# Gates grouped as batches 0-1 and 2-7, the second gate chain inside the first attention batch, and the second expert layer in slot-major form

## The edit

The gates are grouped as batches 0-1 (rows 0-15 and 64-79 of a bank) and 2-7 (rows 0-47 and 64-111). The first group's gate chain moves between the norms of batches 5 and 6, the second group's first part ahead of `kv(0)` and its main part behind `h1(0)`. The head means of batches 2-4 go behind the last norm, those of 5-7 behind `kv(0)`; the matching centring on GpSimd moves with them. Biases are loaded ahead of batch 3. The square root and reciprocal of the expert norms become Ln and Exp on ScalarE. The second expert layer puts each pair of experts on 32 PSUM partitions, by slot, per batch, so that the copies and the transposes fall away.

```diff
-    GB = NB // 2
-    GH = GB * H
+    GB0 = (0, 2)
+    GBN = (2, NB - 2)
+    GH = H * GBN[1]
+    GR = (H * GBN[0], GH)
+    FO = 64
+    GW = FO + GH
...
-        HSZ = QZ[:, 0].rearrange("p r c k i -> p (r c k i)").rearrange("p (e q n) -> p e q n", e=EP, q=2)
+        HSZ = QZ[:, 0].rearrange("p r c k i -> p (r c k i)").rearrange("p (b e m) -> p b e m", b=NB, e=EP)
...
             load(0)
             sp.dma_start(WW[0:H, :], Wi_w).then_inc(w_in, 16)
             sp.dma_start(WW[H:2 * H, :], Wf_w).then_inc(w_in, 16)
+            load(1)
             sp.dma_start(B1L[:], b1.rearrange("(p q) h -> p (q h)", q=2)).then_inc(w_in, 16)
-            load(1)
+            load(2)
+            sp.wait_ge(bg_zero, 1)
+            for s in range(GBN[1]):
+                for g, v in ((0, Wi_b), (1, Wf_b)):
+                    sp.dma_start(BG[g * FO + H * s:g * FO + H * s + H, 0:1], v.unsqueeze(1)).then_inc(bias_in, 16)
+            load(3)
             sp.dma_start(MU[:], mu.rearrange("(k p) e s -> p k (e s)", p=P)).then_inc(mu_in, 16)
-            for b in range(2, NB):
+            for b in range(4, NB):
                 load(b)
...
             for b in range(NB):
-                if b % GB == 0:
-                    sp.wait_ge(split, 4 * (b // GB + 1))
+                g = 0 if b < GB0[1] else 1
+                if b == GB0[g]:
+                    sp.wait_ge(split, 4 * (g + 1))
...
+            for b in range(2, 5):
+                centre(b)
             ev(0)
             ev(1)
+            for b in range(5, NB):
+                centre(b)
...
-            softplus(1)
             decay(0, 0, 4)
+            softplus(1)
+            act.wait_ge(mu_max, 1)
+            act.activation(MUN[:], MUN[:], ACT.Ln).then_inc(mu_ln, 1)
+            act.wait_ge(mu_ln, 1)
+            act.activation(MUN[:], MUN[:], ACT.Exp, scale=-0.5).then_inc(mu_rs, 1)
             for b in range(NB):
+                if b == 1:
+                    token_rows(1)
...
                 for q in range(2):
                     rows = slice(q * HID, q * HID + HID)
-                    act.activation(HSZ[rows, 4 * h:4 * h + 4, q, :], HPB[rows, 4 * h:4 * h + 4, :],
+                    act.activation(HSZ[rows, :, 4 * h:4 * h + 4, q * S:q * S + S].rearrange("p b e s -> p e b s"),
+                                   HPB[rows, 4 * h:4 * h + 4, :].rearrange("p e (b s) -> p e b s", b=NB),
                                    ACT.Gelu).then_inc(hid_sb, 1)
...
             rows_transposes(0)
-            args(0, 0, 4)
+            args(0, 0, 2)
+            gates(NB - 1)
+            args(0, 2, 4)
             scores(0, 0, 0)
...
-            for k in range(DC):
-                for p in range(EP):
-                    if k == 0 and p % 4 == 0:
-                        pe.wait_ge(hid_sb, 2 * (p // 4) + 2)
-                    mm = pe.matmul(PS[:, (2 + 4 * k + p // 2) % 8, (p % 2) * 2 * P:(p % 2 + 1) * 2 * P],
-                                   W2[:, p, k * P:(k + 1) * P], HSZ[:, p].rearrange("p q n -> p (q n)"),
-                                   start=True, stop=True)
-                    if p % 4 == 3:
-                        mm.then_inc(so_ps, 1)
-            pe.wait_ge(soa_sb, 4)
-            pe.wait_ge(sov_sb, 4)
-
-            def soT(b):
+            def slot_out(b):
...
                 for k in range(EC):
-                    for c in range(DC):
-                        tr = pe.transpose(PS[:, 2 + b % 2, k * D + c * P:k * D + (c + 1) * P],
-                                          SOT[:, c, b, k * EPC:(k + 1) * EPC, :].rearrange("p e s -> p (e s)"), ident[:])
-                tr.then_inc(soT_ps, 1)
+                    for j in range(4):
+                        p = 4 * k + j
+                        if b == 0 and j == 0:
+                            pe.wait_ge(hid_sb, 2 * k + 2)
+                        mm = pe.matmul(PS[32 * j:32 * j + 32, 2 + b % 2, k * D:(k + 1) * D], HSZ[:, b, p, :], W2[:, p, :],
+                                       start=True, stop=True)
+                mm.then_inc(so_ps, 1)
...
-            for b in range(NB):
-                norm(b)
-                if b == 0:
-                    weights()
-                if b + 2 < NB:
-                    stats(b + 2)
+            norm(0)
+            weights()
+            norm(1)
+            stats(2)
+            stats(3)
+            norm(2)
+            head_means(0)
+            norm(3)
+            stats(4)
+            gate_rows_a(0)
+            head_means(1)
+            norm(4)
+            stats(5)
+            norm(5)
+            gate_rows_b(0)
+            stats(6)
+            norm(6)
+            stats(7)
+            norm(7)
+            token_cols(0)
+            dve.wait_ge(mu_sum, 1)
+            dve.tensor_scalar(MUN[:], PS[:, 4, 0:ES], NORM_FLOOR_SQ, None, ALU.max).then_inc(mu_max, 1)
+            for b in range(2, 5):
                 head_means(b)
-                if b == 2:
-                    dve.wait_ge(mu_sum, 1)
-                    dve.tensor_scalar(MUN[:], PS[:, 3, 0:ES], NORM_FLOOR_SQ, None, ALU.max).then_inc(mu_max, 1)
-                if b == GB + 1:
-                    gate_rows_a(0)
-            gate_rows_b(0)
-            token_cols(0)
-            gate_rows_a(1)
-            gate_rows_b(1)
...
+            gate_rows_a(1)
             kv(0)
+            for b in range(5, NB):
+                head_means(b)
             cmul(0, 0)
             cmul(0, 1)
             for b in range(NB):
...
                     h1(b)
-                if b == 2:
+                if b == 0:
+                    gate_rows_b(1)
+                if b == 1:
                     token_cols(1)
...
-            for k in range(DC):
-                dve.wait_ge(so_ps, 2 * k + 2)
-                for g in range(2, 4):
-                    dve.tensor_copy(SOT[:, k, :, 4 * g:4 * g + 4, :].rearrange("p b e s -> p e b s"),
-                                    PS[:, (2 + 4 * k + g) % 8, :].rearrange("p (e b s) -> p e b s", e=4, b=NB)).then_inc(sov_sb, 1)
```

More of the change, by code:

```diff
@@ L102, in xattn_ffn @@
         SCL = sb("SCL", [P, 1])
[L103 removed]
+        BG = sb("BG", [GW, 1])
         WW = sb("WW", [2 * H, 3 * D])
         WTA = sb("WTA", [P, 6, 2 * H])
[L106 removed]
         B1L = sb("B1L", [EP, P])
@@ L118, in xattn_ffn @@
         JNK = sb("JNK", [P, D])
-        GT = sb("GT", [2 * GH, SEQ])
-        FA = JNK[0:2 * GH]
+        GT = sb("GT", [GW, SEQ])
+        FA = JNK[0:GW]
         LS = sb("LS", [GH, SEQ])
@@ L132, in xattn_ffn @@
         HB = sb("HB", [P, 2, NC, H, V1])
+        WZ = HB[:].rearrange("p u c h v -> p (u c h v)")[:, 0:4 * (GH - H + 2 * FO)].rearrange("p (k w) -> p k w", k=4)
         SQ = sb("SQ", [P, NC, H, HD])
@@ L165, in xattn_ffn @@
         mu_max = sem("mu_max")
-        mu_sqrt = sem("mu_sqrt")
+        mu_ln = sem("mu_ln")
+        mu_rs = sem("mu_rs")
         mu_step = sem("mu_step")
@@ L180, in xattn_ffn @@
         wz_zero = sem("wz_zero")
+        bg_zero = sem("bg_zero")
         hs_zero = sem("hs_zero")
@@ L373, in _ @@
                 pool.tensor_tensor(RS[:, t:t + NC], LV[:, t:t + NC], neghalf[:, 0:NC], ALU.pow).then_inc(ln_rs, 1)
-                if b == 0:
+                if b == 1:
                     pool.memset(QZ[:, 0], 0.0).then_inc(qz_zero, 1)
+                if b == 2:
+                    pool.memset(GROW[:].bitcast(F32), 1.0).then_inc(rows_one, 1)
+                if b == 3:
+                    pool.memset(QZ[:, 1], 0.0).then_inc(qz_zero, 1)
+                    centre(0)
+                if b == 4:
                     pool.wait_ge(mu_in, 16)
                     pool.tensor_tensor(MUQ, MU[:], MU[:], ALU.mult).then_inc(musq, 1)
[L379 to L382, removed]
+                    centre(1)
                 if b == 5:
                     masks()
-                if b >= 1:
-                    centre(b - 1)
-            centre(NB - 1)
             def ev(b):
-                if b % GB == 0:
-                    pool.wait_ge(rowsT_sb, b // GB + 1)
+                if b in GB0:
+                    pool.wait_ge(rowsT_sb, GB0.index(b) + 1)
                 if b >= 2:
@@ L447, in qk_copy @@
                 act.copy(QKT[:, t].rearrange("p k n -> p (k n)"), PS[:, t % 2, :]).then_inc(qk_sb, 1)
[L448 to L453, removed]
             def softplus(g):
+                f = slice(FO, FO + GR[g])
                 act.wait_ge(row_step, 8 * g + 2)
-                act.activation(FA[GH:], FA[GH:], ACT.Exp).then_inc(sig_e, 1)
+                act.activation(FA[f], FA[f], ACT.Exp).then_inc(sig_e, 1)
                 act.wait_ge(sig_e, g + 1)
-                act.activation(FA[GH:], FA[GH:], ACT.Ln, bias=ones[GH:2 * GH, 0:1]).then_inc(sig_l, 1)
+                act.activation(FA[f], FA[f], ACT.Ln, bias=ones[f, 0:1]).then_inc(sig_l, 1)
             def token_rows(g):
+                r = slice(0, GR[g])
                 act.wait_ge(row_step, 8 * g + 8)
@@ L466, in token_rows @@
                     act.wait_ge(rowsT_ps, 1)
```

(110 more changed lines are left out.)

42 lines of the change are left out of this document (17 added, 25 removed).

## The computation

```python
def _L0_xattn_ref(q, k, v, Wi_w, Wi_b, Wf_w, Wf_b, gn_w, gn_b):      # 8 batches, 256 tokens, dim 256, 8 heads
    gate_in = jnp.concatenate([q, k, v], axis=-1)
    itilde = jnp.einsum('bsd,hd->bhs', gate_in, Wi_w) + Wi_b[None, :, None]
    ftilde = jnp.einsum('bsd,hd->bhs', gate_in, Wf_w) + Wf_b[None, :, None]
    csum = jnp.cumsum(jax.nn.log_sigmoid(ftilde), axis=-1)
    Dtilde = jnp.where(tril, csum[..., :, None] - csum[..., None, :], -inf) + itilde[..., None, :]
    max_d = jnp.max(Dtilde, axis=-1, keepdims=True)
    Ctilde = jnp.einsum('bhid,bhjd->bhij', qh, kh) * jnp.exp(Dtilde - max_d) / TAU
    maxit = jnp.maximum(jnp.abs(jnp.sum(Ctilde, -1, keepdims=True)), jnp.exp(-max_d))
    Htilde = jnp.einsum('bhij,bhjd->bhid', Ctilde, vh) / (maxit + 1e-06)
    ...  # norm over each head, times gn_w, plus gn_b

def _L0_ffn_ref(x, ln_gamma, ln_beta, mu, scale, w1, b1, w2, b2):    # 16 experts x 16 slots, hidden 64
    logits = jnp.einsum('bnd,des->bnes', l2norm(layernorm(x)) * scale, l2norm(mu))
    dispatch, combine = softmax over tokens, softmax over slots
    slot_in = jnp.einsum('bnd,bnes->besd', xn, dispatch)
    h = gelu(jnp.einsum('besd,edh->besh', slot_in, w1) + b1[None, :, None, :])
    slot_out = jnp.einsum('besh,ehd->besd', h, w2) + b2[None, :, None, :]
    out = jnp.einsum('besd,bnes->bnd', slot_out, combine)

x = x + _L0_xattn_ref(_layernorm(x), ctx_1024, ctx_1024, ...)
x = x + _L0_ffn_ref(_layernorm(x), ...)
```

## Where the time went without the edit

| what | value |
|---|---|
| median of 3 runs | 234.95 us (234.28 to 237.01) |
| the profiled execution | 234.55 us, span 232.8 us |
| busy: TensorE / VectorE / ScalarE / GpSimd | 204.4 / 162.8 / 92.9 / 89.0 us |
| chain that ended last, share of span | PE 56%, DVE 25%, POOL 6%, issue 4%, DMA 3% |
| one batch of the attention loop (68.70 to 80.70 us) | 12.00 us, TensorE busy 12.00, VectorE 5.64, clock 1.00 |
| the batch after it (80.70 to 92.70 us) | 12.00 us, TensorE busy 12.00, VectorE 9.06, clock 1.00 |
| combine stage of the experts (212.5 to 229.3 us) | 16.8 us, TensorE busy 16.71, VectorE 10.32, clock 1.00 |

### Its profile

How to read it: one execution, slowest core, us unless ns; L and a number is a source line. 1 busy time by engine, 2 the same in 40 slices (tenths; PEclk the granted TensorE clock), 3 DMA queues, 4 the chain that set the end, 5 groups by cost and what they waited for, 6 DMA issues and landing times.

```text
span 232.8 us, 3458 instructions
## 1 busy us (share of the span) xinstructions
PE 204.4 (88%) x1139; PEld 154.4 (66%) x1139; DVE 162.8 (70%) x393; ACT 92.9 (40%) x227; POOL 89.0 (38%) x118
## 2 busy tenths in 40 slices
PE   0479996698999999999999999886989997896993
PEld 0356663454777777767777778665879885785882
DVE  2699898613235495999998998999996582225673
ACT  2244395621134323223242424597578662621000
POOL 7689873301004327090656564747351000000000
PEclk9999999558999999999999999999799999999999
DMA  4994898000102020202020000100000000000334
GB/s 143 289 338 97 86 195 174 10 0 22 32 0 52 0 54 1 51 1 52 1 48 3 3 0 24 25 0 1 0 3 0 0 0 3 0 0 4 116 109 135
DMA packets 16609, 12.07 MB, mean 52 GB/s; under 512 B 6072, under 2 KB 16576, under 8 KB 16592
## 3 DMA queue, kind: packets, MB, share of 16 engines
q1 hardware_dynamic: 16592, 11.86, 20.4%
HBM read 7.39 MB, written 2.10 MB: 41 GB/s over the span
## 4 chain that ended last, share of the span: by engine, by line
PE 56%; DVE 25%; POOL 6%; issue 4%; DMA 3%; SPq 3%; ACT 2%; DVEq 0%; POOLq 0%
PE PS L683 11%; PE PS L717 10%; PE PS L669 8%; PE PS L874 6%; PE PS L786 4%; PE PS L665 4%; PE PS L851 3%; PE PS L742 2%; DMA X<-in_x 2%; DVE Q L920 2%; POOL VE L331 2%; DVE VM L906 1%; PE PS L864 1%; DVE NRM L1057 1%; DVE VM L903 1%
## 5 line engine op out<-in xcount | busy, mean ns | idle before, releaser
L683 PE MATMUL PS<-QZ,QKT 128*128 128x512 f32 x64 | 36.9, 669 | 0.0
L669 PEld LDWEIGHTS PS<-MROW,GROW 4*128 4x128 f32 x128 | 18.2, 201 | 13.0 <-issue 13.0
L665 PE MATMUL PS<-late,identr 128*128 128x512 f32 x32 | 21.1, 658 | 4.0 <-DMA GROW<-GHL 4.0
L403 POOL TENSOR_TENSOR SM<-SM,neghalf 128x16 f32<-128x16 f32 x8 | 23.9, 2992 | 0.7
L669 PE MATMUL PS<-MROW,GROW 4*128 4x128 f32 x128 | 22.8, 301 | 0.0
L487 ACT ACTIVATE C<-PS 128x512 f32<-128x512 f32 x16 | 9.5, 596 | 33.1 <-PE PS L669 33.1
L487 ACT ACTIVATE D<-PS 128x512 f32<-128x512 f32 x16 | 9.6, 597 | 24.5 <-PE PS L669 24.5
L401 POOL TENSOR_SCALAR SM<-SM 128x16 f32<-128x16 f32 x8 | 2.3, 288 | 44.3 <-DVE SM L1047 44.3
L717 PE MATMUL PS<-VE,D 128*128 128x33 f32 x128 | 17.2, 279 | 0.8 <-DVE D L1006 0.8
L717 PE MATMUL PS<-VE,C 128*128 128x33 f32 x128 | 16.8, 278 | 0.2 <-DVE C L1006 0.2
L717 PEld LDWEIGHTS PS<-VE,D 128*128 128x128 f32 x128 | 15.5, 191 | 2.0 <-DVE D L1006 1.0
(11 more groups left out here) (157 smaller groups left out, 456.5 us busy)
## 6 DMA issues: line engine op xcount, KB each, us to landing
X<-in_x SPq DMA_DIRECT2D x8, 256.0 KB, 5.3
C<-in_ctx SPq DMA_DIRECT2D x16, 128.0 KB, 4.4
QZ<-QKT SPq DMA_DIRECT2D x32, 64.0 KB, 2.0
W<-in_L_ffn_w SPq DMA_DIRECT2D x4, 512.0 KB, 8.4
out<-QKT SPq DMA_DIRECT2D x8, 256.0 KB, 2.1
MU<-in_L_ffn_mu SPq DMA_DIRECT2D x1, 256.0 KB, 4.2
MROW<-MHL SPq DMA_DIRECT2D x16, 8.0 KB
GROW<-GHL SPq DMA_DIRECT2D x16, 8.0 KB
```

The lines of the kernel that those rows point to most:

```text
L403: pool.tensor_tensor(SM[:, u, 8], SM[:, u, 7], neghalf[:], ALU.pow).then_inc(gn_rs, 1)
L665: pe.matmul(PS[:, 4 + k % 2, :].rearrange("p (j i) -> p j i", j=4), identr[:], late[:].unsqueeze(1).to_broadcast([P, 4, P]), start=True, s ...
L669: mm = pe.matmul(PS[:, 4 + k % 2, j * P:(j + 1) * P], GROW[RB * (b % 2):RB * (b % 2) + 4, h, c * P:(c + 1) * P], MROW[RB * (b % 2):RB * (b ...
L683: pe.matmul(PS[:, 2 * c + hh, :], QKT[:, NC * b + c, DC + hh, :], QZ[:, b % 2, :, c, hh, :], start=True, stop=True).then_inc(s_ps, 1)
```

## Forecast, written ahead of the run

The prediction took VectorE's gate chains, which TensorE waits for, and TensorE's clock as deciding. Attention ends about 10 us later (2.7 + 8 + 4 - 4.5), experts return 4.5: 235 + 10 - 4.5, about 240.5 us, range 233.5 to 247.

## On the chip

New time over old: 1.100, so slower.

The changed kernel took 264.71 us (median of 4 executions, 258.68 to 271.59), the kernel before 234.81 us. The ratio of the comparable executions is 1.100 (95% interval 1.088 to 1.112): slower. One thing is needed to read the numbers: executions of the changed kernel and of its variants differ by how long TensorE's clock stays low (258.7 and 258.8 us at mean clock 0.907, 270.7 and 271.6 us at 0.854), and the comparisons use the lower group.

A forecast was written before the change was run, and what follows sets the result against it.

The forecast's parts named there:

- A stall of about 8 us ahead of batch 2's arguments: Attention loop: TensorE waits for the second gate chain's rows, 0.4 + 4.8 + 4.2 us against about 1.4 us of work left.
- Half clock afterwards, about 4 us more: TensorE behind the stall in attention: half clock again, as after the idle 4.0 us in the opening, about 4 us more.
- The head means ahead of the first score product cost 2.7 us: VectorE between kv(0) and the first score product: three head means, 0.97 us each, start the first PV 2.7 us later.
- A head start of 4.5 us: Opening: first arguments at about 39 us, first state product 2 to 7 us earlier; 4.5 us taken off the attention loss.
- The slot-major layer gives 4 to 5 us: Second expert layer: eight 32-column matmuls, about 0.9 us a batch, replace 7.20 us of matmuls, copies and transposes; gain 4 to 5 us.

## Review

### Why the prediction was wrong

The prediction said 240.5 us, in a range of 233.5 to 247, slower; the kernel took 258.7 us in the two faster of its four executions, 23.9 us more than before. The direction and the chief mechanism, a wait and a low clock behind it, were right; the size of the clock's loss was not.

The main cause is the place of the second gate chain on VectorE. It runs behind h1(0), at the end of the first attention batch, and its rows reach TensorE 7.5 us after the engine has run out of work. Behind that wait the granted clock is 0.50 for the whole of the next batch, which takes 23.1 us where it took 12.0 us before. The wait and the slow batch are 18.6 of the 24.3 us between the two traces. Three runs show it:

- With that chain alone moved ahead of ho(0), the wait was gone and that batch ran at clock 1.00 in the profiled execution, which took 241.2 us. The three others took 264.7 to 265.0 us, so the gain in time is that of one execution.
- With such a wait alone put into the kernel before, that kernel lost 12.8 us in three executions and 23.3 us in the profiled one, where the wait was 7.5 us long and the batch behind it took 22.5 us at clock 0.50.
- With extra matmuls filling the waits of the changed kernel, the same batch ran at clock 1.00 in the trace. One execution took 240.9 us at mean clock 0.993; the others took 252.5 to 261.7 us, and in the traced one the clock was lost elsewhere.

Point by point:

- *A stall of about 8 us ahead of batch 2's arguments*: right, 7.5 us. The chain took 4.3 us, the copies 4.1 us, and TensorE had 0.9 us of work left when the chain began.
- *Half clock afterwards, about 4 us more*: the step that failed. The 4 us are about half of the 7.06 us of arguments behind the 4.0 us wait in the trace before. But there the low stretch went on into the scores, 12.0 us at a mean clock of 0.51, which is some 6 us of loss. Behind the wait in the changed kernel the low clock lasted to 106 us and cost 11.1 us in batch 1. The size of such a loss is not fixed: the profiled execution with the wait alone in the kernel before lost 15.8 us beyond the wait's length, and the three others about 5.3 us if their wait was as long.
- *The head means ahead of the first score product cost 2.7 us*: too small. The three batches' head means, at the 0.97 us reckoned for each, are 2.9 us, and they took 3.5 us on VectorE. TensorE waited 4.29 us there, 3.5 us longer than before, and the clock fell to half behind this wait too (0.69 on average in batch 0, 15.9 instead of 11.3 us). The sum had no clock term for this batch and gave no reason for leaving it out. With the three head means moved to where VectorE was idle, batch 0 ran at clock 1.00 in the trace.
- *A head start of 4.5 us*: missed. The first gate chain ended 9.4 us earlier, but the copies of its rows stood in the queue behind the expert weights, and took until 41.45 us beside that traffic; this is read from the trace, as no run moved the loads. The arguments started at 41.45 instead of the 39 us predicted, and the first PV 1.7 us later than before instead of 1.8 us earlier.
- *The slot-major layer gives 4 to 5 us*: right in kind, too large. Four column groups do run side by side: 16 records of 128x256 took 1.0 us, where 32 with the full width took 7.20 us, so a record took 3.6 times less. The Trainium skill ("TensorE: Matmul & The Clock Gate", "Part 3: Packing small matmuls — row/col tiling") says that matmuls in distinct column groups run concurrently and gives 2.38x for three; the trace agrees in kind, with 3.6 for four. But a batch took 2.93 us of slot outputs and combine instead of the 2.6 us reckoned: the slot outputs took 1.0, not 0.9 us, and the combine's eight records 1.93, not 1.73 us, some 2.4 us in eight batches. The stretch shrank by 2.2 us, and the layer alone, put into the kernel before, gained 1.6 us.

Together: 7.1 us more for the clock in batch 1, 4.6 us in batch 0, 3.5 us at the start, 2.3 us less from the experts and 0.8 us in the loop come to 18.3 us; the prediction fell short by 18.2 us.

What stays open is why low stretches differ so much in length between executions of one kernel, and so how much of the total any one order saves. With the chain moved, three of four executions took 265 us; by their mean clocks the difference from the 241 us of the first is the clock's, but none was traced, and where it fell isn't known.

### What to carry to other kernels

A wait on a saturated TensorE has two prices, its length and the low clock behind it, and the second can be the larger; a forecast should give it a wide range, not the one figure that some other stretch shows. Before a chain is moved into a loop, add up from its new place the time until the consumer has its result (chain, queue, landing) and compare it with the work that the consumer has left. A chain that ends earlier helps only if its copies aren't queued behind large loads that nobody needs yet. Where the clock decides, compare every execution: the fastest of four can be the exception.

### What the runs showed of the hardware

- A long low stretch can follow a short wait. In the trace with filled waits the clock was 0.56 on average from 102.2 to 124.0 us, behind a wait of 1.19 us. No run took this wait away, so that it was the cause isn't shown:

```profile
99.92 1.10 PE L691 MATMUL PS<-QZ,QKT 128*128 128x512 f32 x2
102.21 0.72 PE L712 MATMUL PS<-KVS,QKT 128*128 128x132 f32 x4 [1.19 <-DVE KVS L1032]
...
104.59 2.05 PE L691 MATMUL PS<-QZ,QKT 128*128 128x512 f32 x2
```

- The clock may stay low for long although TensorE is fully busy: 83.0 to 106.1 us at 0.50 with the engine busy for 23.08 of 23.10 us. The Trainium skill ("TensorE: Matmul & The Clock Gate", "HAM oscillation — how this bites in real kernels") describes a kernel that falls back to half rate with every wait for data; the trace of the kernel before with one added wait agrees in kind, with clock 0.50 from 76.0 to 110.5 us behind 7.5 us waited.
- Matmuls whose result nobody reads can hold the clock as real ones do: in the trace with filled waits 34 of them ran for 7.8 us at clock 1.00, and the batch behind them at 1.00.
- Executions of one kernel can differ by the clock alone. With the second gate chain moved ahead of ho(0) the spans were 239.2 us at mean clock 0.950 and 262.8 to 263.2 us at 0.864; span times clock, an estimate of the time at full clock, is 227.1 to 227.4 us in all four.
